# Filler products of TensorE set per batch and stage, and a new order of two lanes, in the own part of an eight-core decoder

### Which function is being tuned?

```python
x = layernorm(x + L0_attn(x)); x = layernorm(x + L0_xattn(x, ctx)); x = layernorm(x + L0_ffn(x))
x = layernorm(x + L1_attn(x))    # short convolutions; 16 heads of gated linear attention in chunks of 64
x = layernorm(x + L1_xattn(x))   # 16 heads, softmax over 128 context rows
x = layernorm(x + L1_ffn(x))     # squared relu, then a 5-step spiking count
```

### What does the change do?

The number of filler products is now a string of four digits per stage, one for each batch; stages that had none before may have some, and the scores' stage (`yS0`), which had two ahead of each of its four products, has none. The lane orders of PE, ACT and DVE in the own part are new; GpSimd's is the same. The stages, their work and their waits are the same. Every call of `keep_warm` passes the batch as well.

```diff
@@ the lane orders of the own part
             "pe": (
-                "0000000100001000100100101000100100010100101000110101001010110101100101010001011010100110100110110110"
-                "1100101010100101010010001010011001010101011010011010011110101010011101010011010110010101111111101011"
-                "111111111111"
+                "0100100110100000100001000100100100001001001001010001001010101101000101101010101010001101010110110101"
+                "0010101100101101010010100111000101101000010010110010101101101011001111111001111101111110110110101011"
+                "111110101011"
             ),
             "act": (
-                "0000000010000001000101010010010100110001011110101010011111000100110010111000101001011000010010101010"
-                "00101010000100110100101101111011110111100101111010001011110010111111001111111111"
+                "0100101010000100000100100100101100100001101001010001011010100101110110101000010101011000010000101010"
+                "10101010010110001011000101110101111101100111101111101011101011111100111101110101"
             ),
             "dve": (
-                "0000000000001000001000011011110010011010110101011001000110010101010100100101010011100110010010100111"
-                "01000000101000110010011010111111101101101010101101101010100001110101010111111101111111101111"
+                "0100100000101000101110001000101010001010101011001100000010011010001100110001001101010111000001010010"
+                "11100000001100101010110101110111101001110001010111100110101101011111111111010111101110101101"
             ),
@@ the fillers
-        CFILL = {"lna": 2, "lnav": 2, "conv": 5, "alpha": 3, "X0": 1, "W0": 2, "W1": 3, "W3": 2, "W4": 2, "S": 1,
-                 "norm1": 4, "lngv": 2, "yS0": 2, "yOT": 2, "lny": 3, "lnyv": 3, "lnf": 4}
-        fill = lambda stage: CFILL.get(stage, 0)
+        CFILL = {"lna": "3420", "lnav": "2424", "conv": "2242", "alpha": "3000", "M": "1001", "T0": "0003", "W0": "0101",
+                 "X1": "1000", "W1": "0231", "W2": "2001", "W3": "0002", "X4": "1002", "A": "1000", "W5": "0212",
+                 "S": "0101", "Oi": "0230", "norm1": "2003", "bc": "0203", "lngv": "1212", "yq": "1113", "yOT": "1014",
+                 "yAT": "0432", "lny": "1153", "lnyv": "0152", "fc": "1133", "pj": "0212", "lnf": "1132", "lnfv": "3331"}
+        def fill(stage, it, s):
+
+            return int(CFILL.get(stage, "0" * OWN)[it * LANES + s])
@@ one of the calls
-                    keep_warm(b[u], fill(stage))
+                    keep_warm(b[u], fill(stage, it, s))
                     mm(b[u][:, :], n.qT[rows, :], n.Kbd[rows, 0:HU, :], start=True, stop=True).then_inc(ph.pe[s], ph.PE.step(s, f"{t}S{u}"))
```

More of the change, by code:

```diff
@@ L491, in pe_attention @@
             if stage == t + "OT":
-                keep_warm(b[1], fill(stage))
+                keep_warm(b[1], fill(stage, it, s))
                 pe.wait_ge(ph.act[s], ph.AC.upto(it, t + "O"))
@@ L497, in pe_attention @@
             if stage == t + "AT":
-                keep_warm(b[2], fill(stage))
+                keep_warm(b[2], fill(stage, it, s))
                 pe.wait_ge(ph.dve[s], ph.DV.upto(it, t + "out"))
@@ L1202, in pe_norm @@
             n, b = lane[s], lane[s].bank
-            keep_warm(b[{"lna": 2, "lnf": 2}.get(stage, 0)], fill(stage))
+            keep_warm(b[{"lna": 2, "lnf": 2}.get(stage, 0)], fill(stage, it, s))
             if stage == "lna":
@@ L1301, in advance @@
                     if stage == "conv":
-                        keep_warm(b[2], fill("conv"))
+                        keep_warm(b[2], fill("conv", it, s))
                         dve_did("lna")
@@ L1306, in advance @@
                     if stage == "alpha":
-                        keep_warm(b[1], fill("alpha"))
+                        keep_warm(b[1], fill("alpha", it, s))
                         dve_did("c4m")
@@ L1369, in advance @@
                         held()
-                        keep_warm(b[2], fill("M"))
+                        keep_warm(b[2], fill("M", it, s))
                         for p, src, dst in tiles():
@@ L1393, in advance @@
                         held()
-                        keep_warm(b[2], fill("T0"))
+                        keep_warm(b[2], fill("T0", it, s))
                         for p in range(NP):
@@ L1429, in advance @@
                                 held()
-                                keep_warm(b[0], fill(stage))
+                                keep_warm(b[0], fill(stage, it, s))
                                 for p, src, dst in tiles():
@@ L1451, in advance @@
                         held()
-                        keep_warm(b[2], fill("A"))
+                        keep_warm(b[2], fill("A", it, s))
                         for c in range(2):
@@ L1462, in advance @@
                         held()
-                        keep_warm(b[2], fill("S"))
+                        keep_warm(b[2], fill("S", it, s))
                         for p, src, dst in tiles():
@@ L1470, in advance @@
                         held()
-                        keep_warm(b[0], fill("Oi"))
+                        keep_warm(b[0], fill("Oi", it, s))
                         for c in range(2):
@@ L1488, in advance @@
                     if stage == "norm1":
-                        keep_warm(b[2], fill("norm1"))
+                        keep_warm(b[2], fill("norm1", it, s))
                         act_did("sqO1")
@@ L1499, in advance @@
                         dve_did("f")
-                        keep_warm(b[2], fill("bc"))
+                        keep_warm(b[2], fill("bc", it, s))
                         for p in (0, 4, 1, 5, 2, 6, 3, 7):
@@ L1524, in project @@
                             else:
-                                keep_warm(b[3], fill("yq"))
+                                keep_warm(b[3], fill("yq", it, s))
                                 dve_did("lng")
@@ L1533, in advance @@
                     if stage == "fc":
-                        keep_warm(b[2], fill("fc"))
+                        keep_warm(b[2], fill("fc", it, s))
                         dve_did("lny")
@@ L1540, in advance @@
                     if stage == "pj":
-                        keep_warm(b[2], fill("pj"))
+                        keep_warm(b[2], fill("pj", it, s))
                         dve_did("fr2")
```

### Where does the old version spend its time?

The page is one execution under the profiler, slowest core; times in us unless marked ns, Lnnn a source line. Parts: engine busy times, 40 slices in busy tenths (PEclk is TensorE's granted clock), DMA queues, the critical chain, the costliest instruction groups (busy, mean ns, idle before and its releaser), DMA issues. The chain is left out here.

```text
span 1005.2 us, 24997 instructions; the slowest of 8 cores (1000.7 to 1005.2 us)
## 1 busy us (share of the span) xinstructions
PE 924.0 (92%) x10514; PEld 649.3 (65%) x10514; DVE 682.0 (68%) x1353; ACT 595.2 (59%) x1461; POOL 211.2 (21%) x454
## 2 busy tenths in 40 slices
PE   4999899999999999999999999997588998989987
PEld 3677577666767767766676776774245756566563
DVE  1687888779778777777977877776846444546433
ACT  3556766676675676667667567664644534545332
POOL 3311431240231233134124123311002020020200
PEclk9999999999999999999999999999869999999998
DMA  4600000000000000000000000000000000000000
GB/s 96 204 11 12 2 4 12 9 4 12 10 1 6 14 5 4 13 8 5 12 8 2 8 15 2 2 1 3 4 1 3 3 6 6 4 5 3 3 2 6
DMA packets 21584, 13.30 MB, mean 13 GB/s; under 512 B 9440, under 2 KB 19744, under 8 KB 21472
## 3 DMA queue, kind: packets, MB, share of 16 engines
q1 hardware_dynamic: 21472, 11.70, 4.4%
HBM read 11.43 MB, written 0.26 MB: 12 GB/s over the span
## 5 line engine op out<-in xcount | busy, mean ns | idle before, releaser
L453 DVE TENSOR_REDUCE m_front<-banks 128x4 f32<-128x512 f32 x256 | 174.8, 683 | 37.8 <-PE banks L384 26.7
L455 DVE TENSOR_TENSOR zels_front<-banks,m_front 128x512 f32<-128x512 f32 x256 | 177.1, 692 | 8.8
L433 ACT ACTIVATE PT_front<-banks 128x512 f32<-128x512 f32 x256 | 146.9, 594 | 54.7 <-PE banks L397 53.5
L397 PE MATMUL banks<-ident,zels_front 128*128 128x128 f32 x1024 | 155.3, 280 | 9.1 <-DVE zels_front L455 8.2
L397 PEld LDWEIGHTS banks<-ident,zels_front 128*128 128x128 f32 x1024 | 114.1, 141 | 56.3 <-DVE zels_front L455 35.9
L384 PE MATMUL banks<-Kbd_front,qT_front 32*128 32x512 f32 x512 | 135.6, 645 | 4.2 <-ACT PT_front L433 3.4
L618 ACT ACTIVATE rstd_front<-banks,eps 128x128 f32<-128x128 f32 x160 | 58.8, 367 | 48.3 <-PE banks L782 22.4
L406 PE MATMUL banks<-PT_front,V_front 128*32 128x128 f32 x2048 | 72.4, 277 | 2.1 <-ACT PT_front L433 1.8
L1198 POOL TENSOR_TENSOR PT<-zels,unit 128x512 f32<-128x512 f32 x20 | 25.5, 1276 | 225.9 <-ACT zels L1572 189.0
L446 DVE TENSOR_TENSOR Kbd_front<-banks,headmask 128x512 f32<-128x512 f32 x64 | 44.1, 689 | 40.7 <-PE banks L356 40.0
L333 PE MATMUL banks<-w_q,ident_bf 128*128 128x512 bf16 x202 | 61.4, 405 | 4.5 <-issue 2.3
(11 more groups left out here) (315 smaller groups left out, 1876.7 us busy)
## 6 DMA issues: line engine op xcount, KB each, us to landing
x_front<-in_xT_dram SPq DMA_DIRECT2D x32, 64.0 KB, 3.2
ctxT_front<-in_ctxT_dram SPq DMA_DIRECT2D x32, 48.0 KB, 1.8
mask_u_front<-in_key_mask_dram SPq DMA_DIRECT2D x32, 16.0 KB, 3.6
x_all<-in_w_r_dram SPq DMA_DIRECT2D x2, 256.0 KB, 10.3
w_q<-in_w_q_dram SPq DMA_DIRECT2D x1, 512.0 KB, 6.0
w_k<-in_w_k_dram SPq DMA_DIRECT2D x1, 512.0 KB, 7.2
w_v<-in_w_v_dram SPq DMA_DIRECT2D x1, 512.0 KB, 8.0
w_o_t<-in_w_o_t_dram SPq DMA_DIRECT2D x1, 512.0 KB, 8.4
```

Of the source, the lines that this page charges most:

```text
L397: last = xp(n.bank[at % 2][:, j * P:(j + 1) * P], n.zels[:, at, j * P:(j + 1) * P], ident[:, :])
L433: act.activation(n.PT[:, unit_at(s, u), :], n.bank[u % 2][:, :], ACT.Exp, scale=-1.0).then_inc(ph.act[s], ph.AC.step(s, f"{t}PT{u}"))
L453: dve.tensor_reduce(top, scores, AX_X, ALU.min).then_inc(ph.dve[s], ph.DV.step(s, f"{t}max{u}"))
L455: dve.tensor_tensor(n.zels[:, u, :].rearrange("p (h k) -> p h k", h=HU), scores, top.unsqueeze(2).broadcast_to([P, HU, P]), ALU.subtract). ...
```

### How long did it take before?

| | |
|---|---|
| median of 3 runs | 1007.31 us |
| the profiled execution's own time | 1006.99 us |
| its span | 1005.2 us, cores 1000.7 to 1005.2 us |
| PE busy | 924.0 us (92%) |
| VectorE (DVE) / ScalarE (ACT) busy | 682.0 us (68%) / 595.2 us (59%) |
| filler products (line 333) | 202, busy 61.4 us, mean 405 ns of one |
| their share of the chain that ended last | 4% of the span |

### What happened to the run time?

The edit saved 3.2% of the run time.

The kernel after takes 977.95 us against 1009.98 us of the kernel before on the same chips: a ratio of 0.968, with a 95% interval of 0.962 to 0.975, or 32 us less. That is 15 us under the forecast and 2 us under its range. Each of these two medians is over four runs of which one was in the chip's slow state; the fast runs alone have medians of 1007.31 and 976.44 us, 31 us apart. The slowest core's span fell from 1005.2 to 973.2 us.

The account below looks back on a forecast made before the run. In the last 278 us everything queues behind TensorE, which takes two lanes in one fixed order, with nearly all fillers on the path. Sum: 1007 - 5 (fillers) - 9 (orders) = 993 us, 8 times in 10 between 980 and 1005 us.

Parts of the forecast that it names:

- Scores' fillers: Between the scores' products: without two fillers VectorE's 1.40 us a unit sets the pace, so an attention gains about 1 us, not 2.2.
- Fewer fillers: Last 278 us: 42 of 202 fillers go, worth 9 us, perhaps 5 since some comes back as waiting.
- New orders: One-lane stretches, about 19 us at the start and 27 at the end: interleaving lanes hides perhaps a quarter, some 10 us.
- The way to the other side: Between 750 and 970 us: fewer fillers drop the clock to half in several stages, lanes collide, time becomes 1015 us.

### Why was the prediction wrong?

The direction was right, the size was not: 993 us was forecast, between 980 and 1005 us, and the kernel took 978 us. The step that failed is the price of the fillers between the scores' products, about 1 us an attention: taken out alone, with nothing else changed, they gave 11 us, and put back into the new kernel they cost 21 us. The sum has a slip besides: the text gives the new orders some 10 us, the sum takes 9.

**The main cause.** The scores' four products each use 32 different rows of TensorE. With nothing between them they run at the same time: four took 1.14 us, where one between fillers took 1.12 us. The fillers (128 rows) between them made them run one after another, and an attention's scores held PE for 6.3 us instead of 1.1 us. Over four attentions that is 21 us of PE, in a part where the other lane's work queues behind: some 14 us because the products follow one another, and 7 us for the fillers themselves (with the eight ahead of the first product an attention took 2.9 us). Putting two fillers back ahead of each of these products, and nothing else, took the kernel from 978 to 999.2 us. With an attention's eight fillers kept but moved ahead of the first product, in the kernel before, the four again took 1.14 us and the time fell by 5 us, though no filler had gone; taking the eight out as well brought 6 us more. With the new orders these two shares were not measured apart. Nor did a run put anything else between the products, so which property of a filler parts them, its 128 rows or another, is not shown by itself.

The Trainium skill ("TensorE: Matmul & The Clock Gate", Part 3, Packing small matmuls) says that products on different row groups of the array run concurrently, and states 3.07 times for four with 32 rows and 512 columns. The trace agrees on the overlap and shows more: 4 x 1.12 us in 1.14 us is 3.9 times.

**Scores' fillers: about 1 us an attention.** This step failed twice over. It took 1.06 us as the fixed cost of each product, when four together need no more than that once the fillers are gone. The page before shows it: in the front, where no filler parts them, 256 such products keep PE busy for 135.6 us, 0.53 us each. And it let VectorE's 1.40 us a unit, its reduction and subtraction behind each product, set the price. That bound holds for the lane's own attention: in the last one, where no other lane is left in the kernel before, bare scores (no fillers in that stage) alone shortened the way from the start of VectorE's masking of the query to the end of its last subtraction from 8.3 to 7.0 us, not far from the forecast. The way from the first scores to the end shrank only from 26.2 to 25.9 us (the clock was 0.83 from 960 to 990 us with bare scores, so more may be in it). It does not hold for PE's time, which the other lane can use: between the first and the second attention the same edit saved 3.9 us (50.1 to 46.2), and with the new orders 5.1 us (49.6 to 44.5).

**Fewer fillers: about 5 us.** Thirty-two of the 42 that went were the scores'. They gave their 11 us by where they stood as much as by their number. With the new orders the rest of the new table brought 3 us (980.65 to 977.95 us), with intervals that overlap, so by the time of the slowest core it is not told apart from nothing. In the one profiled execution of each, the own part, from its first filler to the end, took 241.7 to 244.9 us on the eight cores with the new table and 247.1 to 249.6 us without it, so a few us are likely. Under the old orders the same table cost 7 us (998.1 to 1005.0 us), and the granted clock fell: to 0.83 to 0.91 on all cores at 760 to 780 us, and to 0.80 on the two slowest at 850 to 875 us. The number of fillers alone does not tell the time.

**New orders: some 10 us, by overlap at the two ends.** Alone they brought 5 us (1004.2 us), with the clock at half in the last attention on the slowest core; on the three cores of that run whose clock stayed at 1.00 from 760 to 980 us the own part was 7 to 10 us shorter than the median of before. So the size of this term may be about right. The overlap at the ends did come: the stretch with one lane went from 19 us to nothing at the start and from 27 to 6 us at the end. At the start it can have paid: up to the first scores the new orders alone took 74.8 us against 81.0 us. At the end it paid little, since from the last scores to the end the new kernel takes 24.8 us against 26.2 us. There the forecast had read half clock for the whole 27 us; the clock before was 1.00 from 975 to 995 us and at half, 0.54 and 0.50, only in the last 10 us. Of the 33 us between the own parts of the two slowest cores, 8.4 lie before the first scores, 23 between the first and the last, and 1.4 behind.

**What was missing: the two parts need each other.** Bare scores alone saved 11 us, new orders alone 5 us, both 29 us. With the old orders PE stood idle for 6.4 us before the transposes, since VectorE's subtraction had not caught up; the new orders put the other lane's products there, and the wait fell to 0.9 us. The clock is in it too. With the new orders and filled scores, the half clock at the end hid some of the orders' gain: the cores of that run took 991.8 to 1001.8 us, and the slowest one counts. With bare scores and the old orders it fell to 0.66 to 0.83 on all eight cores at 970 to 980 us. How the 13 us by which 29 exceeds 11 and 5 divide between these causes was not measured by itself.

**The way to the other side.** The fear was that fewer fillers would let the clock fall in the middle, to 1015 us. It did with the new table under the old orders, and that kernel still took 1005 us. In the kernel after, the slowest core's clock was 1.00 from 740 to 970 us; three other cores were at 0.93 from 875 to 900 us.

### What carries over to other kernels?

Keep products that use different rows of TensorE next to each other: here two full-width fillers ahead of each made 6.3 us out of 1.1 us. Read the distance from one product to the next, not the duration of one, and ask what it would be without the neighbour; the same product elsewhere in the trace may tell. Time saved on an engine that two lanes share is worth what the other lane can put there, so order and saving have to be tried together; the bound of the own lane's chain is not the bound of the kernel. Where fillers stand matters as much as how many there are: moving 32 of them gained 5 us, taking them out 6 us more. And a table of them belongs to the order it was made for: the same one gained some 3 us under the new orders and lost 7 us under the old.

### What did the runs show of the hardware?

Four products of 32x128 by 32x512 in fp32 on four row groups take 1.14 us, one takes 1.12 us, and two bf16 fillers between them are enough to part them.

At the granted clock of 0.50 the same product took 2.07 us and two fillers 1.03 us, against 1.12 and 0.60 us at 1.00. The clock fell there, with the new orders and fillers between the products, on some cores and not on others of the same run: four of eight stayed at 1.00 from 970 to 980 us, two were at 0.50. With no filler between the products it stayed at 1.00 through all four attentions of the kernel after on the slowest core. But leaving the fillers out does not by itself hold it: with the new table under the old orders the four products of one attention ran together at half clock and took 2.09 us.
